# Two-layer graph network on 8 cores: one tile's row sums moved from VectorE to TensorE, and the degree chains of groups 2 and 7 put earlier in three engines' orders

## The chip, the cores and the metric

The kernel runs on the 8 cores of one Trainium2 chip. Each core runs the same program on its own view of the inputs and writes 512 of the 4096 output rows; the cores do not exchange data. The metric is the device time of the slowest core, in microseconds (us). Before the change the median of 3 runs is 388.96 us (388.27 to 389.14).

## The reference

`x` is 4096 x 256, `adj` is 4096 x 4096, all float32. Two residual layers follow each other, each on `h = relu(layernorm(x))`:

```
layer 0:  h = (h @ W1.T + b1) @ W2.T + b2
          A = adj + I;  d = rowsum(A) ** -0.5
          x = x + (d[:, None] * A * d[None, :]) @ h
layer 1:  e = rowsum(adj) ** -0.5
          x = x + relu(((e[:, None] * adj * e[None, :]) @ h) @ W + b)
```

Both layers need the sum of every row of `adj`. In layer 0 the factor `d` of a group of rows has to be there before that group's rows of `h` can enter a product.

## The kernel before

**Tiles.** The 4096 rows are 8 groups of 512. `adj` is cut into 8 x 8 tiles of 512 x 512 (1 MB each). Tile "r c" holds row group r and column group c, with the column index on the partitions. A core's own group is number 7. The core computes all 8 groups of layer 0 and only its own group of layer 1. Tiles go through 18 slots (`tiles0` to `tiles12`, `more_tiles0` to `more_tiles4`), and 13 of the 77 loads bring a tile a second time. A load into a slot waits until the last readers of the slot's earlier tile are done (line 382).

**Orders by hand.** Each engine works down a list of steps written out in the source: PE_ORDER (TensorE), DVE_ORDER (VectorE), ACT_ORDER (ScalarE), POOL_ORDER (GpSimd) and LOAD_ORDER (SyncE, which issues the DMAs). An engine takes its steps strictly in that order. Each step waits on counters (semaphores) that steps of other engines raise.

**The degree chain of group g.** `sum g c` on VectorE adds a tile to the buffer `rsum` with two instructions (lines 502 and 503). `fold g` adds the two halves into `folded` (line 509). `deg g` on TensorE multiplies `folded` with `pick_one`, which is zero but for a last column of ones, and so sums over the partitions, 2 columns wide (line 841). `degA g` on VectorE takes the sum from PSUM (lines 517 and 523). `pow0 g` and `pow1 g` on GpSimd raise it to the power -0.5 (lines 422 and 424). `d0 g` (lines 546 and 549) and `scaleU g` (line 557) on VectorE scale the group's rows of `h`, in the buffer U. From then on TensorE may use group g as an operand. `d1 g` (line 552) makes the factor of layer 1.

**Products.** Steps `erow r c`, `col r c`, `row r c` and `late r` each multiply one tile with U of group c: 16 matmuls, which are 32 records in the trace, in two halves (line 760, `multiply`). `erow`, `col` and `late` write half 0 to PSUM bank 4 and half 1 to bank 5. A VectorE or ScalarE step then adds that to `acc`: `ecopy` (line 695), `eadd` (line 533), `add` (line 573), `lateadd` (line 583). `wait_bank` lets the next step's half begin only when the same half of the step before has been read. `row r c` collects in banks 0 to 3 and needs no such read. The step kind `ones r c` is in the code as well and uses these same row banks: it multiplies a tile with `pick_one` in the place of U, 130 columns wide. No `ones` step stands in PE_ORDER before the change. Because TensorE's row sums of a group are added up in PSUM, `ones` and `deg` of one group give one total.

**Low parts.** For layer 1 the tiles of the own row are split in a high and a low part. ScalarE makes the high part (`ohi`, line 704). The low part is a subtraction, `low = tile - hi`, on GpSimd (`olo`, line 438) or VectorE (`olov`, line 613). `loop g` (line 429) on GpSimd adds the diagonal's part to `acc`. `norm g` (lines 415 and 416) makes the first layernorm's scale from the squares that `sq g` on ScalarE (line 671) has taken.

Of the kernel before, what the change touches and what calls it, by code (L numbers as in the profile page):

```python
# [36 lines left out]
PE_ORDER = """  # L50
turn 0, hidden 0, turn 1, hidden 1, turn 2, hidden 2, turn 3, hidden 3, turn 4, hidden 4, deg 0, turn 5
hidden 5, col 0 0, erow 1 0, turn 6, erow 3 0, erow 7 0, erow 4 0, erow 6 0, hidden 6, deg 1, erow 2 0
col 0 1, col 1 1, turn 7, erow 5 0, erow 2 1, hidden 7, erow 3 1, deg 2, erow 6 1, erow 5 1, erow 3 2, col 0 2
col 1 2, col 2 2, erow 5 2, erow 7 1, erow 4 1, deg 3, erow 6 2, erow 4 2, col 0 3, col 3 3, col 2 3, row 4 3
col 1 3, deg 4, row 5 3, col 1 4, col 3 4, col 0 4, row 5 4, col 2 4, deg 5, row 6 3, row 6 4, col 0 5
col 3 5, row 6 5, col 1 5, deg 6, row 7 3, col 4 5, col 1 6, col 6 6, row 7 4, bprep, col 3 6, row 7 5
row 7 6, col 0 6, col 5 6, col 2 6, erow 7 2, deg 7, col 5 5, col 4 4, col 2 5, late 0, col 4 6, turn0 0
late 2, proj 0, turn0 2, late 3, proj 2, turn0 3, late 4, proj 3, turn0 4, late 6, proj 4, turn0 6, late 1
own 0, proj 6, turn0 1, late 5, proj 1, late 7, turn0 5, own 2, proj 5, own 3, turn0 7, own 4, proj 7, own 6
own 1, own 5, own 7  # L60
"""
DVE_ORDER = """
sum 0 7, mean 0, mean 1, mean 2, sum 0 4, sum 0 1, sum 0 5, sum 0 0, mean 3, sum 0 3, mean 4, sum 0 2, mean 5
sum 0 6, fold 0, degA 0, d0 0, sum 1 1, mean 6, scaleU 0, add 0 0, d1 0, sum 1 5, sum 1 6, sum 1 3, sum 1 4
sum 1 2, sum 1 7, fold 1, sum 2 2, degA 1, d0 1, scaleU 1, mean 7, add 0 1, sum 2 6, add 1 1, sum 2 7, sum 2 3
sum 2 4, eadd 2 1, sum 2 5, fold 2, d1 1, eadd 3 1, degA 2, eadd 6 1, d0 2, scaleU 2, eadd 5 1, d1 2, sum 3 3
eadd 3 2, add 0 2, sum 3 4, add 1 2, sum 3 7, add 2 2, sum 3 5, eadd 5 2, sum 3 6, eadd 7 1, fold 3, eadd 4 1
degA 3, eadd 6 2, d0 3, scaleU 3, eadd 4 2, d1 3, sum 4 6, add 0 3, add 3 3, sum 4 7, add 2 3, sum 4 5
sum 4 4, fold 4, degA 4, add 1 3, d0 4, scaleU 4, sum 5 7, radd 4, add 1 4, add 3 4, sum 5 6, d1 4, add 0 4
sum 5 5, fold 5, add 2 4, sum 6 7, degA 5, d0 5, scaleU 5, add 0 5, radd 5, sum 6 6, d1 5, fold 6, add 3 5  # L70
degA 6, add 1 5, d0 6, scaleU 6, radd 6, add 4 5, add 1 6, add 6 6, add 3 6, sum 7 7, add 0 6, add 5 6
add 2 6, fold 7, eadd 7 2, d1 6, add 5 5, degA 7, add 4 4, d0 7, scaleU 7, add 2 5, badd, radd 7, lateadd 0
olov 0 0, add 4 6, lateadd 2, x1 0, d1 7, stats2 0, lateadd 3, x1 2, lateadd 4, stats2 2, x1 3, lateadd 6
stats2 3, ylow 0, x1 4, lateadd 1, stats2 4, ylow 2, x1 6, ylow 3, olov 3 0, lateadd 5, stats2 6, x1 1
lateadd 7, stats2 1, ylow 4, x1 5, olov 4 0, stats2 5, olov 4 1, ylow 6, olov 6 1, olov 6 0, ylow 1, x1 7
stats2 7, olov 5 0, olov 1 1, ylow 5, olov 5 1, ylow 7, olov 7 1
"""
ACT_ORDER = """
relu0 0, turned0 0, sq 0, relu0 1, ucopy 0, turned0 1, sq 1, ucopy 1, relu0 2, turned0 2, sq 2, relu0 3
ucopy 2, turned0 3, relu0 4, ucopy 3, turned0 4, sq 3, ucopy 4, relu0 5, turned0 5, ucopy 5, relu0 6, sq 4  # L80
ecopy 1 0, ecopy 3 0, turned0 6, ecopy 7 0, ecopy 4 0, ecopy 6 0, ecopy 2 0, relu0 7, sq 5, ucopy 6, turned0 7
ecopy 5 0, ucopy 7, sq 6, ohi 0 0, ohi 0 1, ohi 2 0, sq 7, ohi 2 1, b2a 0, turned 0, b2a 2, turned 2, turned 3
b2a 3, relu 0, turned 4, b2a 4, yhi 0, relu 2, turned 6, yhi 2, b2a 6, ohi 3 0, relu 3, yhi 3, turned 1
ohi 3 1, b2a 1, relu 4, b2a 5, turned 5, yhi 4, relu 6, ohi 4 0, yhi 6, ohi 4 1, b2a 7, ohi 6 0, relu 1
ohi 6 1, yhi 1, ohi 1 0, turned 7, ohi 1 1, ohi 5 0, relu 5, ohi 5 1, yhi 5, ohi 7 0, relu 7, yhi 7, ohi 7 1
"""
POOL_ORDER = """
norm 0, norm 1, pow0 0, loop 0, b1b, pow1 0, norm 2, pow0 1, pow1 1, loop 1, norm 3, norm 4, pow0 2, pow1 2
loop 2, norm 5, pow0 3, loop 3, pow1 3, pow0 4, pow1 4, loop 4, pow0 5, norm 6, pow1 5, pow0 6, loop 5, loop 6
olo 2 1, pow1 6, olo 2 0, norm 7, olo 0 1, pow0 7, ds 0, loop 7, pow1 7, b2 0, ds 2, b2 2, ds 3, norm2 0, b2 3  # L90
ds 4, norm2 2, b2 4, ds 6, norm2 3, b2 6, ds 1, norm2 4, b2 1, ds 5, olo 3 1, norm2 6, b2 5, ds 7, norm2 1
b2 7, norm2 5, olo 1 0, norm2 7, olo 7 0
"""

LOAD_ORDER = """
x 0, weights, t 0 7 17, x 1, t 0 4 16, t 0 3 15, x 2, t 0 6 14, t 0 1 13, x 3, t 0 5 12, t 0 0 11, t 0 2 10
x 4, t 3 0 9, t 1 6 8, x 5, t 7 0 7, t 1 3 6, t 1 1 5, t 6 0 4, x 6, t 1 0 3, t 1 5 2, t 1 4 1, t 4 0 0
t 1 2 17, t 1 7 11, x 7, t 2 2 3, t 2 0 9, t 2 6 7, t 2 3 0, t 5 0 11, t 2 7 4, t 2 1 9, t 2 4 13, t 3 1 5
t 2 5 4, t 6 1 11, t 5 1 9, t 3 2 13, t 3 3 4, t 5 2 5, t 3 4 11, t 3 7 9, t 3 5 13, t 7 1 10, t 3 6 17
t 4 1 9, t 6 2 3, t 4 2 5, t 4 4 10, t 4 6 9, t 4 7 3, t 4 3 5, t 4 5 15, t 5 3 4, t 5 4 3, t 5 7 0, t 5 5 5  # L100
t 2 4 6, t 5 6 4, t 6 3 0, t 6 7 1, t 1 7 11, t 6 4 16, t 7 5 3, t 6 6 6, t 6 5 1, t 7 0 0, t 7 3 16, t 2 5 12
t 7 4 1, t 7 6 2, more, t 5 7 8, t 7 7 6, t 7 2 3, t 3 7 4, xa 0, t 2 7 7, t 0 7 5, t 4 7 10, xa 2, xa 3
t 6 7 12, t 7 5 5, xa 4, t 7 3 9, xa 6, xa 1, xa 5, xa 7, t 7 1 7
"""
# [859 lines left out]
```

How the kernel before makes its waits and increments, by code:

```python
        def wait_loaded(engine, stay):  # L310
            engine.wait_ge(slot_in[stay[0]], 16 * stay[1])
# [1 line left out]
        def wait_low(engine, g, half):  # L313
            if ("olov", g, half) in nth:
                engine.wait_ge(lov_ok, nth["olov", g, half])
            else:
                engine.wait_ge(lo_ok, nth["olo", g, half])
# [1 line left out]
        def wait_multiplied(engine, g):  # L320
            if len(stays[OWN, g]) == 1:
                engine.wait_ge(unit_ps, max(unit_of[step] for step in (("row", OWN, g), ("erow", OWN, g), ("late", g))
                                            if step in unit_of and (step[0] != "late" or g == OWN)) + 2)
# [9 lines left out]
        def wait_added(engine, r, half):  # L334
            steps = [step for step in adds if step[1] == r]
            if steps:
                engine.wait_ge(add_ok, 2 * adds.index(steps[-1]) + half + 1)
# [1 line left out]
        def wait_row_read(engine, r):  # L340
            if ("acc", r) in nth:
                engine.wait_ge(acc_ok, nth["acc", r])
            elif ("radd", r) in nth:
                engine.wait_ge(radd_ok, 2 * nth["radd", r])
            else:
                engine.wait_ge(degA_ok, r + 1)
# [1 line left out]
        def wait_by_itself(engine, r, half):  # L349
            for step in by_itself[r][-1:]:
                engine.wait_ge(ecopy_ok if step[0] == "ecopy" else eadd_ok, 2 * nth[step] + half - 1)
# [1 line left out]
        @block.sync  # L354
# [34 lines left out]
                sp.wait_ge(res_ok, b + 1)  # L389
                sp.dma_start(out[b], hY[:, 1, b]).then_inc(out_st, 16)
            sp.wait_ge(out_st, 16 * QB)
```

## Time and profile before

| | |
|---|---|
| median of 3 runs | 388.96 us (388.27 to 389.14) |
| time of the profiled execution | 389.87 us |
| its span on the slowest core (core 0) | 388.3 us |
| spans of the 8 cores | 383.3 to 388.3 us |
| TensorE busy | 343.7 us (88%) |
| VectorE, ScalarE, GpSimd busy | 206.4, 106.9, 91.3 us |
| granted TensorE clock on core 0, mean | 0.955 |

The span runs from a core's first to its last instruction. A granted clock of 1.00 is TensorE's upper level (2.4 GHz), 0.50 the lower (1.2 GHz). DMA share is how busy the core's 16 DMA engines are. In a timeline row the bracket says how long the engine had been idle before and what released it.

### The profile page before, as it was taken

The page shows a single profiled execution, that of the slowest core. Times are in us where ns is not written, and L with a number is a line of the kernel's source. Part 1 is how long each engine was busy: PE and PEld are TensorE (multiplying, and loading weights), DVE is VectorE, ACT ScalarE, POOL GpSimd, SP SyncE. Part 2 cuts the span into 40 slices and gives each one's busy share as a digit, 9 for nine tenths or more (in the row PEclk, how much of TensorE's full clock was granted, in tenths as well). Part 3 has the DMA queues.
Part 4 walks back from the last instruction along what each step waited for, and adds up shares of the span by engine and source line. Part 5 has one row for each costly group of instructions (what it writes and reads, how often), then busy time and mean ns, then how long its engine had stood idle before and what let it go on. Part 6 is the DMA issues. An engine that isn't in the chain of part 4 may idle for free.

```text
span 388.3 us, 7439 instructions; the slowest of 8 cores (383.3 to 388.3 us)
## 1 busy us (share of the span) xinstructions
PE 343.7 (88%) x2634; PEld 329.9 (85%) x2634; DVE 206.4 (53%) x387; ACT 106.9 (28%) x232; POOL 91.3 (24%) x98
## 2 busy tenths in 40 slices
...
GB/s 157 320 314 323 333 328 336 320 344 327 328 334 332 291 295 281 322 351 277 312 342 341 342 268 164 208 108 130 208 186 293 3 213 43 71 164 2 0 2 56
DMA packets 14869, 90.93 MB, mean 234 GB/s; under 512 B 1776, under 2 KB 2800, under 8 KB 4976
## 3 DMA queue, kind: packets, MB, share of 16 engines
...
## 4 chain that ended last, share of the span: by engine, by line
PE 76%; DMA 14%; DVE 4%; ACT 3%; issue 2%; SPq 1%; DVEq 0%; ACTq 0%
PE ps L760 55%; DMA tiles<-adj 9%; PE ps L884 4%; PE ps L934 3%; PE ps L932 3%; PE ps L933 3%; DMA more_tiles<-adj 3%; DMA xs<-x 2%; PE ps L841 1%; PE ps L751 1%; ACT xs L671 1%; PE ps L801 1%; DVE rsum L502 1%; DVE xsum L490 1%; PE ps L871 1%
## 5 line engine op out<-in xcount | busy, mean ns | idle before, releaser
L760 PE MATMUL ps<-U,tiles 128*128 128x129 f32 (+1 forms) x1696 | 199.9, 279 | 5.0 <-DVE U L557 2.2
L760 PEld LDWEIGHTS ps<-U,tiles 128*128 128x128 f32 x1696 | 196.5, 195 | 6.1 <-issue 5.8
L704 ACT ACTIVATE hi<-tiles 128x1024 fp32r<-128x1024 f32 x16 | 16.6, 1051 | 157.1 <-PE ps L760 147.0
L573 DVE TENSOR_TENSOR acc<-acc,ps 128x258 f32<-128x258 f32 x56 | 23.2, 422 | 62.9 <-PE ps L760 62.7
L422 POOL TENSOR_TENSOR power<-degree,half_neg 128x4 f32<-128x4 f32 x8 | 8.1, 1009 | 153.5 <-DVE degree L523 153.5
L760 PE MATMUL ps<-U,more_tiles 128*128 128x129 f32 (+1 forms) x352 | 41.2, 275 | 0.1
L760 PEld LDWEIGHTS ps<-U,more_tiles 128*128 128x128 f32 x352 | 40.2, 191 | 0.5 <-issue 0.3
L751 PE MATMUL ps<-ident,hY 128*128 128x128 f32 x64 | 10.3, 314 | 27.7 <-ACT hY L666 23.9
L751 PEld LDWEIGHTS ps<-ident,hY 128*128 128x128 f32 x64 | 8.4, 162 | 28.7 <-issue 28.7
L801 PE MATMUL ps<-W1s,turned 128*128 128x128 f32 x128 | 25.3, 379 | 5.5 <-ACT turned L679 5.5
L801 PEld LDWEIGHTS ps<-W1s,turned 128*128 128x128 f32 x128 | 23.7, 286 | 7.2 <-issue 7.2
L502 DVE TENSOR_TENSOR rsum<-rsum,tiles 128x1024 f32<-128x1024 f32 x19 | 23.2, 1223 | 9.5 <-DMA tiles<-adj 8.8
L438 POOL TENSOR_TENSOR low<-tiles,hi 128x1024 fp32r<-128x1024 f32 x6 | 15.3, 2547 | 41.8 <-PE ps L760 37.1
L503 DVE TENSOR_TENSOR rsum<-rsum,tiles 128x1024 f32<-128x1024 f32 x19 | 23.3, 1225 | 2.0
L932 PE MATMUL ps<-hi,Yparts 128*128 128x512 f32 x56 | 22.5, 401 | 0.0
L934 PE MATMUL ps<-low,Yparts 128*128 128x512 f32 x56 | 21.8, 390 | 0.0
L933 PE MATMUL ps<-hi,Yparts 128*128 128x512 f32 x56 | 21.8, 389 | 0.0
L451 POOL TENSOR_TENSOR xs<-xs,rsum 128x1024 f32<-128x1024 f32 x8 | 19.0, 2377 | 11.5 <-ACT rsum L714 11.5
L714 ACT ACTIVATE rsum<-b2s,ds 128x256 f32<-128x256 f32 x32 | 13.6, 496 | 28.7 <-POOL ds L445 28.7
L533 DVE TENSOR_TENSOR acc<-acc,ps 128x260 f32<-128x260 f32 x22 | 9.2, 424 | 17.5 <-PE ps L760 17.3
L595 DVE SCALAR_TENSOR_TENSOR xs<-ps,U,xs 128x256 f32<-128x256 f32 x32 | 13.7, 479 | 6.0 <-PE ps L884 5.5
L730 ACT ACTIVATE hY<-xs,ln_bias,ln_scale 128x256 f32<-128x256 f32 x32 | 16.5, 587 | 0.0
...
## 6 DMA issues: line engine op xcount, KB each, us to landing
...
```

The costliest lines, as they stand in the source:

```text
L451: nc.gpsimd.tensor_tensor(xs[:, i % X_RING], xs[:, i % X_RING], bias2, ALU.add).then_inc(x_b2, 1)
L502: then(nc.vector.tensor_tensor(rsum[:, :, :], rsum[:, :, :], tile[:, 0:2], ALU.add))
L503: last = nc.vector.tensor_tensor(rsum[:, :, :], rsum[:, :, :], tile[:, 2:4], ALU.add)
L573: nc.vector.tensor_tensor(acc[:, at, 0:COL_ONE], acc[:, at, 0:COL_ONE], ps[:, 4 + half, 0:2 * UW].rearrange("p (b n) -> p b n", b=2)[:, :, ...
L704: nc.scalar.activation(hi[:, place], half_tile(stay[0], half)[0], ACT.Copy).then_inc(hi_ok, 1)
L730: last = nc.scalar.activation(hY[:, i % 2, b], xs[:, i % X_RING, b], ACT.Relu, bias=ln_bias[:, i % 2, b:b + 1], scale=ln_scale[:, i % 2, b ...
L751: last = nc.tensor.transpose(ps[:, bank, at:at + P], src[:, 2 * half + b, f * P:(f + 1) * P], ident[:, :])
L760: last = nc.tensor.matmul(ps[:, bank, b * UW + cols.start:b * UW + cols.stop], tile[:, j, at:at + P], operand(j), start=opens and b == 0 a ...
L801: last = nc.tensor.matmul(ps[:, BANK_H, b * HID:(b + 1) * HID], turned[:, b // 2, at:at + P], W1s[:, f], start=f == 0, stop=f == KF - 1)
L932: nc.tensor.matmul(ps[:, f, :], Yhi, high[:, j], start=first, stop=False)
L933: nc.tensor.matmul(ps[:, f, :], Ylo, high[:, j], start=False, stop=False)
L934: last = nc.tensor.matmul(ps[:, f, :], Yhi, low_half[:, j], start=False, stop=False)
```

## The change

One new step, `ones 2 5`, stands on TensorE between `erow 3 1` and `deg 2`, and `sum 2 5` is gone from VectorE: row 2's last tile is now summed by TensorE. On VectorE `degA 2` and `d0 2`, `scaleU 2` stand ahead of `eadd 3 1` and `eadd 6 1`; `d1 6` stands 10 steps earlier, behind `radd 6`; `degA 7` stands ahead of `add 5 5`, and `d0 7`, `scaleU 7` ahead of `add 4 4`. On ScalarE `sq 7` stands ahead of three `ohi`. On GpSimd `pow1 6`, `norm 7` and `pow0 7` stand ahead of the three `olo` (and `pow1 6` also ahead of `loop 5`). The loads keep their order, but the second filling of the slot of tile 2 5 now waits for `ones 2 5`. The strings are wrapped anew and 13 blank lines are gone, so every line of the code after them has a number lower by 13. Nothing but the orders differs.

The new step, as one line of PE_ORDER and its successor:

```
-col 0 1, col 1 1, turn 7, erow 5 0, erow 2 1, hidden 7, erow 3 1, deg 2, erow 6 1, erow 5 1, erow 3 2, col 0 2
+col 1 1, turn 7, erow 5 0, erow 2 1, hidden 7, erow 3 1, ones 2 5, deg 2, erow 6 1, erow 5 1, erow 3 2, col 0 2
```

**VectorE, from the second instruction of `sum 2 4` on.** Line 533 is an `eadd`, `rsum<-rsum` a sum, `rowsum` and `degree` are `degA`, `U<-degree` and what follows are `d0` and `scaleU`. Before:

```order
L503 TENSOR_TENSOR rsum<-rsum,more_tiles0 128x1024
L533 TENSOR_TENSOR acc<-acc,ps 128x260 x2
L502 TENSOR_TENSOR rsum<-rsum,tiles4 128x1024
L503 TENSOR_TENSOR rsum<-rsum,tiles4 128x1024
L509 TENSOR_TENSOR folded<-rsum 128x512
L552 SCALAR_TENSOR_TENSOR d1<-degree,power 128x4
L533 TENSOR_TENSOR acc<-acc,ps 128x260 x2
L517 TENSOR_TENSOR rowsum<-ps,acc 128x4
L523 TENSOR_SCALAR degree<-rowsum 128x4 x2
L533 TENSOR_TENSOR acc<-acc,ps 128x260 x2
L546 SCALAR_TENSOR_TENSOR U<-degree,power 128x4
```

The same place now, with the line numbers lower by 13:

```order
L490 TENSOR_TENSOR rsum<-rsum,more_tiles0 128x1024
L520 TENSOR_TENSOR acc<-acc,ps 128x260 x2
L496 TENSOR_TENSOR folded<-rsum 128x512
L539 SCALAR_TENSOR_TENSOR d1<-degree,power 128x4
L504 TENSOR_TENSOR rowsum<-ps,acc 128x4
L510 TENSOR_SCALAR degree<-rowsum 128x4 x2
L520 TENSOR_TENSOR acc<-acc,ps 128x260 x2
L533 SCALAR_TENSOR_TENSOR U<-degree,power 128x4
```

The two instructions of the sum are gone, and the `eadd` of step `erow 3 1` has moved from before `rowsum` to behind `degree`.

**VectorE, from `eadd 7 2` to `add 2 5`.** Line 573 is an `add`. Before:

```order
L533 TENSOR_TENSOR acc<-acc,ps 128x260 x2
L552 SCALAR_TENSOR_TENSOR d1<-degree,power 128x4
L573 TENSOR_TENSOR acc<-acc,ps 128x2x129 x2
L517 TENSOR_TENSOR rowsum<-ps,acc 128x4
L523 TENSOR_SCALAR degree<-rowsum 128x4 x2
L573 TENSOR_TENSOR acc<-acc,ps 128x2x129 x2
L546 SCALAR_TENSOR_TENSOR U<-degree,power 128x4
L549 TENSOR_TENSOR scale0<-U,rstd0 128x4
L557 TENSOR_TENSOR U<-U,scale0 128x4x128
L573 TENSOR_TENSOR acc<-acc,ps 128x2x129 x2
```

Now:

```order
L520 TENSOR_TENSOR acc<-acc,ps 128x260 x2
L504 TENSOR_TENSOR rowsum<-ps,acc 128x4
L510 TENSOR_SCALAR degree<-rowsum 128x4 x2
L560 TENSOR_TENSOR acc<-acc,ps 128x2x129 x2
L533 SCALAR_TENSOR_TENSOR U<-degree,power 128x4
L536 TENSOR_TENSOR scale0<-U,rstd0 128x4
L544 TENSOR_TENSOR U<-U,scale0 128x4x128
L560 TENSOR_TENSOR acc<-acc,ps 128x2x129 x4
```

The first `add` (of `col 5 5`) now stands behind `degree`, and the second (of `col 4 4`) behind all three instructions of `d0 7` and `scaleU 7`.

**GpSimd, up to `ds 0`.** `acc<-acc,U` is a `loop`, `low<-tiles,hi` an `olo`, `var` and `rstd` are `norm 7`, `power` is a `pow`. Before:

```order
L429 TENSOR_TENSOR acc<-acc,U 128x520 x2
L438 TENSOR_TENSOR low<-tiles,hi 128x1024
L424 TENSOR_TENSOR power<-degree,half_neg 128x4
L438 TENSOR_TENSOR low<-tiles,hi 128x1024
L415 TENSOR_SCALAR var<-square 128x4
L416 TENSOR_TENSOR rstd<-var,half_neg 128x4
L438 TENSOR_TENSOR low<-tiles,hi 128x1024
L422 TENSOR_TENSOR power<-degree,half_neg 128x4
L445 TENSOR_TENSOR ds<-acc,U 128x4
```

Now:

```order
L411 TENSOR_TENSOR power<-degree,half_neg 128x4
L416 TENSOR_TENSOR acc<-acc,U 128x520 x2
L402 TENSOR_SCALAR var<-square 128x4
L403 TENSOR_TENSOR rstd<-var,half_neg 128x4
L409 TENSOR_TENSOR power<-degree,half_neg 128x4
L425 TENSOR_TENSOR low<-tiles,hi 128x1024 x3
L432 TENSOR_TENSOR ds<-acc,U 128x4
```

The three `olo` now stand in one block directly behind `pow0 7`.

## Rows read from the trace of the kernel before

**Rows 1.** Spans and mean granted clock of the three slowest cores.
```profile
core 0: 388.3 us, clock 0.955
core 6: 385.7 us, clock 0.985
core 7: 387.2 us, clock 0.965
```

**Rows 2.** Waits, TensorE, core 0: us in total, times, longest (core 7's second is alike).
```profile
PE ps L841 <- DVE folded L509: 2.6, 1, 2.6
PE ps L760 <- DVE acc L573: 1.8, 1, 1.8
```

**Rows 3.** Timeline, core 0, group 2: start us, us, engine, line, operation, [idle before].
```profile
114.72 3.82 PE L760 MATMUL ps<-U,tiles 128*128 128x130 f32 x32 [0.92 <-DMA tiles<-adj]
117.48 1.23 DVE L502 TENSOR_TENSOR rsum<-rsum,tiles 128x1024 f32<-128x1024 f32 x1 [3.21 <-DMA tiles<-adj]
120.13 9.45 SPq L387 DMA_DIRECT2D tiles<-adj  x3
120.21 0.69 DVE L509 TENSOR_TENSOR folded<-rsum 128x512 f32<-128x512 f32 x1 [0.17 <-DVE rsum L503]
121.16 1.54 PE L841 MATMUL ps<-pick_one,folded 128*128 128x2 f32 x8 [2.63 <-DVE folded L509]
122.95 0.16 DVE L517 TENSOR_TENSOR rowsum<-ps,acc 128x4 f32<-128x4 f32 x1 [1.30 <-PE ps L841]
123.22 0.24 DVE L523 TENSOR_SCALAR degree<-rowsum 128x4 f32<-128x4 f32 x2
```

**Rows 4.** Timeline, TensorE alone, core 0, from the step behind `deg 2` on.
```profile
122.56 10.18 PE L760 MATMUL ps<-U,tiles 128*128 128x130 f32 x64
132.58 3.74 PE L760 MATMUL ps<-U,more_tiles 128*128 128x130 f32 x32
158.11 0.95 PE L841 MATMUL ps<-pick_one,folded 128*128 128x2 f32 x8
158.92 7.41 PE L760 MATMUL ps<-U,tiles 128*128 128x130 f32 x64
166.16 3.73 PE L760 MATMUL ps<-U,more_tiles 128*128 128x129 f32 x32
```

**Rows 5.** Stretches, core 0: us, busy of PE, PEld, DVE, ACT, POOL, PEclk, DMA share, GB/s.
```profile
114.00:118.50 4.50, 3.78 (x32) 3.65 (x32) 1.29 (x2) 2.45 (x9) 0.00 (x0) 1.00 0.99 331
124.00:128.00 4.00, 4.00 (x20) 4.00 (x20) 0.42 (x1) 0.00 (x0) 1.58 (x2) 0.50 1.03 332
280.30:284.00 3.70, 3.70 (x33) 3.70 (x34) 0.89 (x5) 0.00 (x0) 3.70 (x3) 1.00 0.59 248
```

**Rows 6.** Timeline, TensorE alone, core 7, around `deg 2` and near 210 us.
```profile
113.22 3.82 PE L760 MATMUL ps<-U,tiles 128*128 128x130 f32 x32 [0.42 <-DVE acc L533]
120.17 1.02 PE L841 MATMUL ps<-pick_one,folded 128*128 128x2 f32 x8 [3.13 <-DVE folded L509]
121.06 9.06 PE L760 MATMUL ps<-U,tiles 128*128 128x130 f32 x64
129.96 3.74 PE L760 MATMUL ps<-U,more_tiles 128*128 128x130 f32 x32
...
210.49 3.82 PE L760 MATMUL ps<-U,more_tiles 128*128 128x130 f32 x32 [1.43 <-DMA more_tiles<-adj]
```

**Rows 7.** Timeline, core 0, group 7.
```profile
273.81 0.95 PE L841 MATMUL ps<-pick_one,folded 128*128 128x2 f32 x8
274.12 2.35 POOL L438 TENSOR_TENSOR low<-tiles,hi 128x1024 fp32r<-128x1024 f32 x1 [37.12 <-PE ps L760]
274.62 3.82 PE L760 MATMUL ps<-U,tiles 128*128 128x129 f32 x32
277.43 2.34 POOL L438 TENSOR_TENSOR low<-tiles,hi 128x1024 fp32r<-128x1024 f32 x1
277.56 2.23 DVE L552 SCALAR_TENSOR_TENSOR d<-degree,power 128x4 f32<-128x4 f32 x1 [2.98 <-POOL power L424]
279.71 0.74 DVE L573 TENSOR_TENSOR acc<-acc,ps 128x258 f32<-128x258 f32 x2
280.27 14.54 PE L760 MATMUL ps<-U,tiles 128*128 128x129 f32 x128 [1.82 <-DVE acc L573]
283.48 1.01 POOL L422 TENSOR_TENSOR power<-degree,half_neg 128x4 f32<-128x4 f32 x1
285.00 0.16 DVE L549 TENSOR_TENSOR scale<-U,rstd 128x4 f32<-128x4 f32 x1 [0.17 <-DVE U L546]
285.33 0.69 DVE L557 TENSOR_TENSOR U<-U,scale 128x512 f32<-128x512 f32 x1 [0.17 <-DVE scale L549]
291.81 1.22 DVE L613 TENSOR_TENSOR low<-tiles,hi 128x1024 fp32r<-128x1024 f32 x1
292.04 1.05 POOL L445 TENSOR_TENSOR ds<-acc,U 128x4 f32<-128x4 f32 x1 [7.55 <-DVE acc L583]
```

More of the change, by code:

```diff
@@ L51 @@
 turn 0, hidden 0, turn 1, hidden 1, turn 2, hidden 2, turn 3, hidden 3, turn 4, hidden 4, deg 0, turn 5
-hidden 5, col 0 0, erow 1 0, turn 6, erow 3 0, erow 7 0, erow 4 0, erow 6 0, hidden 6, deg 1, erow 2 0
-col 0 1, col 1 1, turn 7, erow 5 0, erow 2 1, hidden 7, erow 3 1, deg 2, erow 6 1, erow 5 1, erow 3 2, col 0 2
+hidden 5, col 0 0, erow 1 0, turn 6, erow 3 0, erow 7 0, erow 4 0, erow 6 0, hidden 6, deg 1, erow 2 0, col 0 1
+col 1 1, turn 7, erow 5 0, erow 2 1, hidden 7, erow 3 1, ones 2 5, deg 2, erow 6 1, erow 5 1, erow 3 2, col 0 2
 col 1 2, col 2 2, erow 5 2, erow 7 1, erow 4 1, deg 3, erow 6 2, erow 4 2, col 0 3, col 3 3, col 2 3, row 4 3
[L55 to L60, printed above, removed]
+col 1 3, deg 4, row 5 3, col 1 4, col 3 4, col 0 4, row 5 4, col 2 4, deg 5, row 6 3, row 6 4, col 0 5, col 3 5
+row 6 5, col 1 5, deg 6, row 7 3, col 4 5, col 1 6, col 6 6, row 7 4, bprep, col 3 6, row 7 5, row 7 6, col 0 6
+col 5 6, col 2 6, erow 7 2, deg 7, col 5 5, col 4 4, col 2 5, late 0, col 4 6, turn0 0, late 2, proj 0, turn0 2
+late 3, proj 2, turn0 3, late 4, proj 3, turn0 4, late 6, proj 4, turn0 6, late 1, own 0, proj 6, turn0 1
+late 5, proj 1, late 7, turn0 5, own 2, proj 5, own 3, turn0 7, own 4, proj 7, own 6, own 1, own 5, own 7
 """
@@ L65 @@
 sum 1 2, sum 1 7, fold 1, sum 2 2, degA 1, d0 1, scaleU 1, mean 7, add 0 1, sum 2 6, add 1 1, sum 2 7, sum 2 3
[L66 to L74, printed above, removed]
@@ L75 @@
-lateadd 7, stats2 1, ylow 4, x1 5, olov 4 0, stats2 5, olov 4 1, ylow 6, olov 6 1, olov 6 0, ylow 1, x1 7
-stats2 7, olov 5 0, olov 1 1, ylow 5, olov 5 1, ylow 7, olov 7 1
+sum 2 4, eadd 2 1, fold 2, d1 1, degA 2, eadd 3 1, d0 2, scaleU 2, eadd 6 1, eadd 5 1, d1 2, sum 3 3, eadd 3 2
+add 0 2, sum 3 4, add 1 2, sum 3 7, add 2 2, sum 3 5, eadd 5 2, sum 3 6, eadd 7 1, fold 3, eadd 4 1, degA 3
+eadd 6 2, d0 3, scaleU 3, eadd 4 2, d1 3, sum 4 6, add 0 3, add 3 3, sum 4 7, add 2 3, sum 4 5, sum 4 4, fold 4
```

46 lines of the change are left out of this document (27 added, 19 removed).

## The prediction

> **What bounds the kernel now.** I read the spans of the cores first [rows 1]: core 0 is the slowest (388.3 us), core 7 is 1.1 us behind it, so the time follows whichever of the two is later. Then TensorE's waits [rows 2]. After 114.72 us core 0's TensorE stands still for only two stretches worth a term: 2.63 us before `deg 2`, where it waits for `folded`, and 1.82 us near 279 us, where it waits for an `add` to empty its PSUM bank. Outside of these it multiplies almost without a gap to the end, so whatever a change adds to or takes from TensorE's own line moves the end by as much. The change aims at both waits, and core 7 has them too: 3.13 us at the first [rows 6], and the same row as core 0 for the second [rows 2].
>
> A third loss stands beside the first. Behind `deg 2` two tiles take 132.58 - 122.56 = 10.02 us; the same form of work behind `deg 3` takes 166.16 - 158.92 = 7.24 us [rows 4]. The granted clock says why: 0.50 from 124 to 128 us, 1.00 before the wait [rows 5]. That is the lower of TensorE's two levels (1.2 GHz), and what came before it was the stop of 2.63 us and the `deg`. The 1.82 us stop near 279 us was followed by a clock of 1.00 [rows 5], the 0.92 us stop at 114 us as well [rows 3, 5].
>
> **Group 2 (`ones 2 5`, `degA 2` ahead of `eadd 3 1`).** Removed from VectorE: two instructions of 1.23 us behind the landing of tile 2 5, seen at 117.48 [rows 3]. Added on TensorE: 16 matmuls, 32 records, at full clock half of 7.24 us, 3.62 us [rows 4]; say 3.58, the pitch without the modelled tail of the last record. `erow 3 1` runs from 114.72, the next step can start at about 118.53 (121.16 less the 2.63 of idling) [rows 3], and the tile is there a microsecond earlier, so `ones` runs from 118.53 to 122.1. `fold 2` is long done by then, its last input being `sum 2 4`. `deg 2`, 0.81 us at full clock (158.92 - 158.11 [rows 4]), ends at 122.9. Before, the step behind it started at 122.56. So the extra tile costs only 0.35 us by itself, and since TensorE does not stop ahead of `deg`, the clock should stay up.
>
> But VectorE now sits in `degA 2`, waiting for that `deg 2`, and `eadd 3 1` is queued behind it. `erow 6 1`, the next step on TensorE, needs the bank that `eadd 3 1` reads. Before, it was read while TensorE waited, for nothing. Now: `rowsum` starts 0.24 us after `deg` (122.95 against 121.16 + 1.54 [rows 3]), so at 123.15; the `degree` pair 0.27 later, with 0.24 of its own; then one `eadd` half of 0.42 us as line 573 has it (two in 0.74 [rows 7]), ending at 124.05; TensorE follows 0.14 us behind such an instruction (279.71 + 0.42 = 280.13, then 280.27 [rows 7]). `erow 6 1` starts at 124.2, a new stop of 1.3 us. Its two tiles at full clock end at 124.2 + 7.24 = 131.4, where before it was 132.58. **Core 0 gains 1.2 us.**
>
> On core 7 the same sum starts from 117.04 (120.17 - 3.13): `ones` to 120.6, `deg` to 121.4, the stop of 1.3 to 122.7, two tiles to 129.95, against 129.96 before [rows 6]. It gains nothing; there the low clock had cost 1.7 us (129.96 - 121.06 = 8.9 against 7.24), on core 0 2.8. Core 6, the third in order, ends 1.5 us before core 7 [rows 1], so a core that loses some tenths here stays behind these two.
>
> The load of tile 3 3 into the slot now waits for `ones 2 5` (122.1) instead of the sum, which released it at 120.13 [rows 3]. The DMA queue is still full then, with a share of 1.03 until 128 us [rows 5], so this costs a few tenths of DMA time, hidden by the readers of 3 3, which come much later. Core 7 waits 1.43 us for a tile at 210 us [rows 6]. A TensorE that is earlier or later by some tenths can win or lose them in that wait. I take it as +-0.5 us and put it in the range.
>
> **Group 7.** `d1 6` no longer waits for `pow1 6` behind an `olo`; today it starts at 277.56 and is held 2.23 us instead of some 0.16, until GpSimd's subtraction of 277.43 ends, and the `add` of `col 5 5` stands behind it. That is the whole 1.82 us stop [rows 7]. In the same time base (shifts of group 2 left out), `deg 7` ends at 274.76, `degA 7` is done 0.75 later, 275.5, `pow0 7` takes 1.01 and ends at 276.65. `col 5 5` is not delayed: its halves end at 276.67 and 278.46 and the `add` halves take 0.42 behind each, to 279.04. So `col 4 4` starts at 278.45 and ends at 282.05, 1.82 us earlier than today. The stop is gone from here.
>
> What is late next: `add 4 4` is now behind `d0 7` and `scaleU 7`, and `pow0 7` releases not only these but, on GpSimd itself, three `olo` of 2.34 us each, back to back: 276.65 to 279.0, to 281.4, to 283.8. The row to read is the 277.56 one: a VectorE instruction with both inputs in SBUF does not run beside such a subtraction; it starts when that ends. The other way round, `ds` on GpSimd took 1.05 us, until VectorE's `low` subtraction (both inputs in SBUF) was through [rows 7]. The `add` instructions read PSUM and are not held. After the `add` halves, `d0 7`'s first instruction is ready at 279.0, just as the first `olo` ends. Its result takes 0.17 us to release line 549 [rows 7]; by then the second `olo` is running, so 549 gets through at 281.4 and 557 behind the third at 283.8, ending at 284.4. If GpSimd wins at 279.0, the three are pushed back by one each and 557 ends at 284.5: the same. Then half 0 of `add 4 4`, 0.42 less an overlap of 0.1, and 0.14: TensorE starts `col 2 5` at 284.9 where it was ready at 282.05. **A stop of 2.85 us for one of 1.82: 1.0 us lost.**
>
> The Trainium skill, page "SBUF — State Buffer", section "Who interferes with whom" and the list above it, says that the port pair that VectorE and GpSimd share is an exclusive lock, held for a whole instruction, and that VectorE instructions with two SBUF inputs take part. By this rule the two TENSOR_TENSOR instructions (549, 557) are held like the 552 of the rows, which is what the sum above does; the rows hold only a SCALAR_TENSOR_TENSOR, and by them alone a rival stays open, priced below.
>
> The clock: a stop of 2.85 us lies with those of 2.63 and 3.13, behind which the clock went to 0.50, and not with 1.82, behind which it stayed [rows 3, 5 to 7]. Those stops had a `deg` of little work behind them, this one has not. So it will fall on most cores but not on all, and it costs then what it cost core 7, **1.7 us** (bounds: 0 and core 0's 2.8). With two slow cores it is enough that one of them falls.
>
> `sq 7`, `norm 7` and `pow1 6` earlier cost nothing: GpSimd has been idle for 37 us when its first `olo` starts [rows 7], and ScalarE, which feeds `norm 7`, has as little to do there. `d1 6` earlier runs in VectorE's slack.
>
> **The sum**, against the profiled execution (389.87 us, of which span 388.3): core 0: -1.2 + 1.0 + 1.7 = +1.5, span 389.8. Core 7: 0.0 + 1.0 + 1.7 = +2.7, span 389.9. The later one is +1.6, time 391.5. The median of the runs shown is 0.9 below the profiled execution: 388.96 + 1.6 = 390.6. I say 390.5.
>
> **Rivals.**
> A. *The clock does not fall at group 7.* Then core 0 ends at 388.1, core 7 at 388.2: 388.8, no change. For: no row shows a bare stop of 2.85 us. Against: the sizes above.
> B. *The clock also falls at group 2*, since the new 1.3 us stop and the 0.8 us `deg` come together. For: this little work has followed all earlier falls. Against: the sum, 2.1 us, is smaller than any that led to one. +1.7: 392.2.
> C. *Only the SCALAR_TENSOR_TENSOR is held*, the faster case. Place: 281.4 to 283.8. If lines 549 and 557 pass beside an `olo`, 557 ends between 280.3 (first instruction through at 279.0) and 282.5 (behind the second `olo`), `add 4 4` gets its bank free at latest at 283.0, and the stop is 0 to 0.95. Group 7 then gives -1.8 to -0.9 and no low clock: 388.3 - 1.2 - 0.9 = 386.2 for core 0, 387.2 - 0.9 = 386.3 for core 7, so 387.0, or 386.1 with no stop. It decides where the bank is free before 283.9: there the stop is no longer than today's. For: no TENSOR_TENSOR of VectorE is seen held. Against: `ds`, held by one.
> D. *The change does not do what it says at group 2*: tile 2 5 lands later than `erow 3 1` ends on a slow core. The row shows it a microsecond ahead; folded into the range.
>
> **Chances.** Forecast (390.5, its own range 389.8 to 391.6) 0.45; A 0.21; B 0.11; C 0.23. A change within 0.2% (+-0.8 us) can't be told from none here. Slower takes the forecast and B, less 0.01: 0.55. Same takes most of A and the edge of the forecast: 0.21. Faster is C and the edge of A: 0.24. The range, 386.9 to 392.3, leaves out the better half of C and the worst of B, 2 in 10.
>
> **What would show it.** Group 2: a stop on TensorE of about 1.3 us behind `deg 2`, ended by an `eadd`, clock 1.00 from 114 us on, and the third step behind it (`erow 3 2`) 1.2 us earlier on core 0. Group 7: no stop ahead of `col 4 4`; one of about 2.9 us ahead of `col 2 5`, ended by an `add`; lines 549 and 557 of before longer by 2 us each, each ending with an `olo`; a stretch at 0.50 behind it. The forecast is wrong if those lines keep 0.16 and 0.69 us, or if the clock stays at 1.00 behind the longer stop.

## The result and the profile after

The changed kernel takes 391.99 us (median of 6 runs, 391.04 to 393.54), the kernel before 389.1 in the same comparison. The ratio is 1.0085, with a 95% interval of 1.006 to 1.0109: slower by 2.9 us by the medians, 3.3 by the ratio. The prediction said slower by 1.6 (390.5). The direction was right, the size was half of what was measured.

The spans of the changed kernel, the view of [rows 1]:

```profile
core 0: 387.4 us, clock 0.982
...
core 5: 388.7 us, clock 0.956
core 6: 389.5 us, clock 0.947
core 7: 387.8 us, clock 0.964
```

Core 6 is now the slowest, and core 0 has become *shorter* than in [rows 1] (388.3). Over the 8 cores the mean span went from 385.5 to 388.6. So there is a rise of 3.1 us on the mean core, and one of only 1.2 on the slowest (388.3 to 389.5). Core 0 was 1.8 us ahead before any step that the change moved had run: its `erow 3 1`, which started at 114.72 us before [rows 3], behind a wait for a tile, starts at 112.98 now. On the mean of the 8 cores the end of that step did not shift (116.9 us in both), so this is scatter between two executions and not the change. Comparing the two slowest cores of two profiled executions hides most of the change. By that comparison (389.87 us before, 391.04 after, the profiled executions' own times) the forecast of 391.5 would even look a little high.

TensorE's waits on core 6 after 105 us, the view of [rows 2] (us in total, times, longest):

```profile
PE ps L747 <- DVE acc L560: 3.0, 1, 3.0
PE ps L747 <- DVE acc L520: 2.3, 3, 1.3
PE ps L747 <- DMA tiles<-adj: 1.1, 1, 1.1
```

The wait for `folded` is gone and so is the 1.8 us wait for the `add`. A wait of 1.3 for an `eadd` (line 520) and one of 3.0 for an `add` (line 560) stand in their place. The timeline of core 6 after the change, to set beside [rows 3, 7] (start, us, engine, line, operation, [idle before]):

```profile
115.95 3.74 PE L747 MATMUL ps<-pick_one,tiles 128*128 128x130 f32 x32
119.52 0.95 PE L828 MATMUL ps<-pick_one,folded 128*128 128x2 f32 x8
120.98 0.24 DVE L510 TENSOR_SCALAR degree<-rowsum 128x4 f32<-128x4 f32 x2
121.19 0.76 DVE L520 TENSOR_TENSOR acc<-acc,ps 128x260 f32<-128x260 f32 x2
121.76 9.05 PE L747 MATMUL ps<-U,tiles 128*128 128x130 f32 x64 [1.29 <-DVE acc L520]
...
275.06 6.97 POOL L425 TENSOR_TENSOR low<-tiles,hi 128x1024 fp32r<-128x1024 f32 x3
277.45 2.30 DVE L533 SCALAR_TENSOR_TENSOR U<-degree,power 128x4 f32<-128x4 f32 x1
279.92 2.12 DVE L536 TENSOR_TENSOR scale<-U,rstd 128x4 f32<-128x4 f32 x1 [0.17 <-DVE U L533]
282.22 0.69 DVE L544 TENSOR_TENSOR U<-U,scale 128x512 f32<-128x512 f32 x1 [0.17 <-DVE scale L536]
282.83 0.75 DVE L560 TENSOR_TENSOR acc<-acc,ps 128x258 f32<-128x258 f32 x2
283.39 12.43 PE L747 MATMUL ps<-U,tiles 128*128 128x129 f32 x96 [2.95 <-DVE acc L560]
```

Group 2: the new step runs at the pitch foretold (115.95 to 119.52 is 3.57), `deg` follows without a wait, and the stop behind it is 1.29. But the two tiles after it take 9.05 us here. The sum had them at full clock: 7.24 us from start to next start, which is 7.40 in such a row, with the tail of the last record. The same place on core 0, TensorE alone:

```profile
122.38 7.40 PE L747 MATMUL ps<-U,tiles 128*128 128x130 f32 x64 [1.29 <-DVE acc L520]
129.62 2.62 PE L747 MATMUL ps<-U,more_tiles 128*128 128x130 f32 x22
```

The waits are the same and the speeds are not. The stretches tell why; in the view of [rows 5], core 6 behind `deg 2`, then core 6 and core 5 behind the 2.9 us stop:

```profile
123.00:127.00 4.00, 4.00 (x25) 4.00 (x24) 1.12 (x2) 0.00 (x0) 2.85 (x4) 0.62 1.05 381
...
284.00:288.00 4.00, 4.00 (x27) 4.00 (x27) 0.42 (x1) 0.00 (x0) 0.00 (x0) 0.69 0.95 280
...
285.00:288.00 3.00, 3.00 (x29) 3.00 (x28) 0.42 (x1) 0.00 (x0) 0.00 (x0) 1.00 0.99 223
```

TensorE is busy all through in each. On core 6 the granted clock (0.62 and 0.69) is a mean of both levels, since a part of the stretch ran at 1.2 GHz; on core 5 it stayed at 2.4 GHz. At group 2 the clock fell on 2 of the 8 cores (3 and 6), at group 7 on all but core 5.

**Two stretches.** To compare kernels I cut each core's trace at the ends of TensorE's steps. The *group 2 stretch* runs from the end of `erow 3 1` to the end of half 0 of `erow 3 2`. The *group 7 stretch* runs from half 0 of `col 5 5` to half 1 of `late 0`. Between and behind them nothing changed: from the end of `erow 3 2` to that of `row 7 3` 97.8 us before and 97.9 after, on to the end of `col 5 5` 44.2 and 44.2, from `late 0` to the end of the span 97.1 and 97.1 (means of 8 cores). The first of the three holds the wait for a tile near 210 us [rows 6]. It moved the mean by about 0.1 us, though single cores took from 97.2 to 99.4 there, before as well as after. The group 7 stretch was 14.57 on every core before and 17.06 after (15.68 on core 5, 17.02 to 17.33 on the others). The group 2 stretch was 14.95 before, from 14.16 to 16.00; it is 15.25 now, 14.84 on six cores and 16.49 on two. So on the mean core of these two executions group 7 adds 2.5 us and group 2 adds 0.3.

### The profile page after: what moved, and what is told of

Its sections match the earlier page's. It is cut to its first block, busy times and chain, and to the rows that moved or that the text cites. A ratio compares the mean times of both kernels' runs of the same rounds, so it can differ in the third digit from the quotient of the medians.

```text
span 389.5 us, 7499 instructions; the slowest of 8 cores (387.4 to 389.5 us)
## 1 busy us (share of the span) xinstructions
PE 347.6 (89%) x2666; PEld 333.8 (86%) x2666; DVE 205.1 (53%) x385; ACT 107.0 (27%) x232; POOL 91.8 (24%) x98
## 4 chain that ended last, share of the span: by engine, by line
PE 81%; DMA 8%; DVE 4%; ACT 3%; issue 3%; SPq 1%; DVEq 0%; ACTq 0%
PE ps L747 57%; DMA more_tiles<-adj 5%; PE ps L871 4%; PE ps L788 3%; PE ps L921 3%; PE ps L919 3%; PE ps L920 3%; DMA tiles<-adj 3%; PE ps L738 2%; PE ps L828 1%; ACT hY L653 1%; PE ps L858 1%; PE ps L753 1%; DVE rsum L489 1%; DVE xsum L477 1%
## 5 line engine op out<-in xcount | busy, mean ns | idle before, releaser
L738 PE MATMUL ps<-ident,hY 128*128 128x128 f32 x64 | 12.0, 348 | 26.3 <-ACT hY L653 20.9
L738 PEld LDWEIGHTS ps<-ident,hY 128*128 128x128 f32 x64 | 9.8, 181 | 27.3 <-issue 27.3
L489 DVE TENSOR_TENSOR rsum<-rsum,tiles 128x1024 f32<-128x1024 f32 x18 | 22.0, 1222 | 5.1 <-DMA tiles<-adj 4.4
L490 DVE TENSOR_TENSOR rsum<-rsum,tiles 128x1024 f32<-128x1024 f32 x18 | 22.1, 1225 | 1.9
```

The costliest lines, as they stand in the source:

```text
L489: then(nc.vector.tensor_tensor(rsum[:, :, :], rsum[:, :, :], tile[:, 0:2], ALU.add))
L490: last = nc.vector.tensor_tensor(rsum[:, :, :], rsum[:, :, :], tile[:, 2:4], ALU.add)
L738: last = nc.tensor.transpose(ps[:, bank, at:at + P], src[:, 2 * half + b, f * P:(f + 1) * P], ident[:, :])
```

## The experiments

Each kernel ran beside the kernel before on the same chip: experiments 1 to 4 on one (before: 386.76 us), 5 to 8 on a second (386.36) and 9 to 11 on a third (386.51). The chip of the result above was another, or ran slower by 2.5 us; ratios allow for that.

**1. Group 2 alone.** `ones 2 5` and the two VectorE moves of that group. TensorE's and VectorE's order:

```diff
-... hidden 7, erow 3 1, deg 2, erow 6 1, ...
+... hidden 7, erow 3 1, ones 2 5, deg 2, erow 6 1, ...
-eadd 2 1, sum 2 5, fold 2, d1 1, eadd 3 1, degA 2, eadd 6 1, d0 2, scaleU 2, ...
+eadd 2 1, fold 2, d1 1, degA 2, eadd 3 1, d0 2, scaleU 2, eadd 6 1, ...
```

> Only the group 2 part of the change (the ones step, degA 2 and d0 2 earlier); group 7 as before. Theory M: the forecast took group 2's gain from the one core whose clock had been low longest; over all 8 cores the stretch from the end of erow 3 1 to the first half of erow 3 2 gets 0.3 us longer on the mean (14.95 to 15.25 us), so the median rises by 0 to 0.7 us. Theory S: the forecast's own term holds, the slowest core gains and the median falls by 0.5 to 1.2 us. Both expect a stop of TensorE of 1.3 us behind deg 2, ended by an eadd.

Measured: 387.81 us, ratio 1.0033 (1.0014 to 1.0052): 1.3 us lost by the ratio. Theory M had 0 to 0.7 lost and theory S a gain of 0.5 to 1.2, so S is out. M has the direction, and its upper edge lies just within the interval (0.5 to 2.0). The stretch is 14.84 or 14.85 on five cores and 16.49 or 16.50 on three. One of the three, TensorE alone on core 1:

```profile
118.87 0.95 PE L840 MATMUL ps<-pick_one,folded 128*128 128x2 f32 x8
121.11 9.05 PE L759 MATMUL ps<-U,tiles 128*128 128x130 f32 x64 [1.29 <-DVE acc L532]
```

The same 1.29 us stop as in the changed kernel, and the low clock behind it.

**2. Group 7 alone**: all moves of `d1 6`, `degA 7`, `d0 7`, `scaleU 7`, `sq 7`, `pow1 6`, `norm 7` and `pow0 7`, group 2 as before. VectorE's and GpSimd's order:

```diff
-eadd 7 2, d1 6, add 5 5, degA 7, add 4 4, d0 7, scaleU 7, add 2 5, ...
+eadd 7 2, degA 7, add 5 5, d0 7, scaleU 7, add 4 4, add 2 5, ...
-loop 6, olo 2 1, pow1 6, olo 2 0, norm 7, olo 0 1, pow0 7, ds 0, ...
+loop 6, norm 7, pow0 7, olo 2 1, olo 2 0, olo 0 1, ds 0, ...
```

> Only the group 7 part of the change (VectorE, ScalarE, GpSimd); group 2 as before. Theory M: nearly the whole loss sits here, the stop ahead of col 2 5 is 2.9 us and the clock falls on most cores, +2.3 to +2.8 us on the median. A rival, that the two parts make each other worse (the loss of 2.9 us comes only with both), expects +1.0 to +1.7 here.

Measured: 388.57 us, ratio 1.0055 (1.0033 to 1.0077): 2.1 us lost, which lies between the ranges of the two theories and within error of both. The stretch rose from 14.57 to 17.26, with the clock fallen on all 8 cores (17.02 to 17.35). That is 2.7 us, as theory M has it.

This trace also holds the *unchanged* group 2 eight times more, and shows what I had not allowed for. TensorE alone, on core 0 and then on core 4:

```profile
116.45 1.37 PE L841 MATMUL ps<-pick_one,folded 128*128 128x2 f32 x8 [2.43 <-DVE folded L509]
117.68 10.36 PE L760 MATMUL ps<-U,tiles 128*128 128x130 f32 x64
127.88 3.75 PE L760 MATMUL ps<-U,more_tiles 128*128 128x130 f32 x32
...
116.05 1.02 PE L841 MATMUL ps<-pick_one,folded 128*128 128x2 f32 x8 [0.89 <-DVE folded L509]
116.93 7.41 PE L760 MATMUL ps<-U,tiles 128*128 128x130 f32 x64
124.18 3.74 PE L760 MATMUL ps<-U,more_tiles 128*128 128x130 f32 x32
```

Core 0 looks like core 0 of [rows 3, 4]: a wait of 2.43 and a low clock. Core 4 waits 0.89 us and keeps the full clock. Its stretch is 10.97 us, core 0's 15.81.

**3. Group 2 with `eadd 3 1` left ahead of `degA 2`**, which takes the 1.3 us stop away and keeps the `ones` step:

```diff
-... fold 2, d1 1, degA 2, eadd 3 1, d0 2, scaleU 2, eadd 6 1, ...
+... fold 2, d1 1, eadd 3 1, degA 2, d0 2, scaleU 2, eadd 6 1, ...
```

> The ones step on TensorE with sum 2 5 gone, but eadd 3 1 left ahead of degA 2; group 7 as before. If the 1.3 us stop comes from eadd 3 1 being queued behind degA 2, it is gone, TensorE runs through from erow 3 1 to erow 3 2 at a clock of 1.00 in about 13.5 us on every core, and the median falls by 1.0 to 1.6 us. If the extra tile costs its 3.6 us somewhere else (a later load of tile 3 3, a wait near 210 us), the gain is below 0.5 us.

Measured: 385.46 us, ratio 0.9981 (0.9959 to 1.0003): a gain of 0.7 us that is not clear of the noise, and less than the 1.0 to 1.6 expected. The timeline of its core 0:

```profile
118.96 0.95 PE L840 MATMUL ps<-pick_one,folded 128*128 128x2 f32 x8
119.77 3.83 PE L759 MATMUL ps<-U,tiles 128*128 128x130 f32 x32
...
123.20 0.99 DVE L532 TENSOR_TENSOR acc<-acc,ps 128x260 f32<-128x260 f32 x2
...
123.77 3.82 PE L759 MATMUL ps<-U,tiles 128*128 128x130 f32 x32 [0.17 <-DVE acc L532]
```

No stop behind `deg`, 0.17 before the next step, and the stretch is 13.82 or 13.83 on all 8 cores: no fall of the clock. So the 1.3 us stop comes from the place of one `eadd`. The same holds in experiment 5; without the stop the clock fell on none of these 16 cores.

**4. Group 7 with `add 4 4` left ahead of `d0 7`**, everything else of that group as changed:

```diff
-eadd 7 2, degA 7, add 5 5, d0 7, scaleU 7, add 4 4, add 2 5, ...
+eadd 7 2, degA 7, add 5 5, add 4 4, d0 7, scaleU 7, add 2 5, ...
```

> The group 7 part of the change but with add 4 4 left ahead of d0 7 and scaleU 7; group 2 as before. If the stop ahead of col 2 5 comes from add 4 4 being queued behind the three instructions that GpSimd's subtractions hold, there is no stop at either place, col 5 5 to late 0 takes 12.8 us instead of 14.6, and the median falls by 1.6 to 1.9 us, though the three instructions are held as long as after the change. If the subtractions hold TensorE's bank in another way, a stop of over 1 us stays and the gain is below 0.8 us.

Measured: 384.49 us, ratio 0.9946 (0.9924 to 0.9967): 2.1 us gained, somewhat more than the 1.6 to 1.9 expected. The stretch is 12.51 on all cores. Its core 0:

```profile
269.54 18.11 PE L760 MATMUL ps<-U,tiles 128*128 128x129 f32 x160
...
271.55 6.98 POOL L438 TENSOR_TENSOR low<-tiles,hi 128x1024 fp32r<-128x1024 f32 x3
...
277.51 1.03 DVE L546 SCALAR_TENSOR_TENSOR U<-degree,power 128x4 f32<-128x4 f32 x1
278.72 0.16 DVE L549 TENSOR_TENSOR scale<-U,rstd 128x4 f32<-128x4 f32 x1 [0.17 <-DVE U L546]
```

TensorE runs 160 records without a gap. The three `olo` are back to back as in the changed kernel. `d0 7` still waits until the last of them ends (271.55 + 6.98 = 278.53, and 277.51 + 1.03 = 278.54), but the `add` that TensorE needs by then has gone ahead of it. `d0 7` is held for less time than expected, since it comes later; the line 549 instruction, which starts after the last `olo`, takes 0.16.

**5. Both repairs together**, experiment 4 with the `ones` step and group 2 as in experiment 3:

```diff
-... erow 3 1, deg 2, erow 6 1, ...
+... erow 3 1, ones 2 5, deg 2, erow 6 1, ...
-... eadd 2 1, sum 2 5, fold 2, d1 1, eadd 3 1, degA 2, eadd 6 1, d0 2, scaleU 2, ...
+... eadd 2 1, fold 2, d1 1, eadd 3 1, degA 2, d0 2, scaleU 2, eadd 6 1, ...
```

> The whole change but with eadd 3 1 left ahead of degA 2 and add 4 4 left ahead of d0 7. If the two stops were all that the change cost, both are gone and the two gains add up: -0.7 (eadd first alone) and -2.1 us (add first alone), together -2.4 to -3.2 us on the median. If the ones step is worth nothing once the rest is right, it lies at -1.7 to -2.3 us, like the group 7 part alone.

Measured: 384.16 us, ratio 0.9951 (0.9934 to 0.9967): 1.9 us gained. The two gains do not add up; it is the same as experiment 4 without any `ones` step. So moving the tile's row sum to TensorE is worth nothing that can be measured, even with its stop removed. Its group 2 stretch of 13.83 stands against a mean of 14.1 for the old code.

**6. One `olo` ahead of `pow0 7`**, with experiment 2's other moves, so that two and not three hold VectorE:

```diff
-loop 6, norm 7, pow0 7, olo 2 1, olo 2 0, olo 0 1, ds 0, ...
+loop 6, norm 7, olo 0 1, pow0 7, olo 2 1, olo 2 0, ds 0, ...
```

> The group 7 part of the change, with one of the three subtractions (olo 0 1) ahead of pow0 7 instead of behind it; group 2 as before. If VectorE's three instructions are held by the block of three subtractions, the block of two lets the last one through 2.3 us earlier: the stop ahead of col 2 5 is 0.5 to 0.9 us instead of 2.9, the clock stays at 1.00 there, col 5 5 to late 0 takes 13.2 to 13.6 us, and the median is 0.9 to 1.4 us below before. If the stop comes from add 4 4 standing behind d0 7 and scaleU 7 as such, it stays near 2.9 us and the median is 1.8 us above before.

Measured: 385.73 us, ratio 0.9983 (0.9964 to 1.0002): 0.7 us less, not clear of the noise, where 0.9 to 1.4 was expected. Its core 0:

```profile
270.48 4.66 POOL L438 TENSOR_TENSOR low<-tiles,hi 128x1024 fp32r<-128x1024 f32 x2
...
272.87 2.29 DVE L546 SCALAR_TENSOR_TENSOR U<-degree,power 128x4 f32<-128x4 f32 x1
275.34 0.16 DVE L549 TENSOR_TENSOR scale<-U,rstd 128x4 f32<-128x4 f32 x1 [0.17 <-DVE U L546]
275.67 0.69 DVE L557 TENSOR_TENSOR U<-U,scale 128x512 f32<-128x512 f32 x1 [0.17 <-DVE scale L549]
...
276.84 7.39 PE L760 MATMUL ps<-U,tiles 128*128 128x129 f32 x64 [0.99 <-DVE acc L573]
```

One instruction is held less. The stop falls from 2.9 to 0.99, where 0.5 to 0.9 was expected; the clock stays up on all cores, and the stretch is 13.73. That settles what held line 549 in the changed kernel. The instruction, its operands and VectorE's order are the same in both, and the third `olo` behind the other two is what went.

**7. Experiment 2 with 12 filler matmuls ahead of `col 2 5`.** They multiply the identity with itself into unused PSUM columns and compute nothing that is needed, so that the stop is there for the data but not for the clock:

```diff
-... deg 7, col 5 5, col 4 4, col 2 5, late 0, ...
+... deg 7, col 5 5, col 4 4, warm 12, col 2 5, late 0, ...
```

> The group 7 part of the change, with 12 matmuls that compute nothing needed (identity by identity into an unused part of a bank, about 0.22 us each) on TensorE ahead of col 2 5. They fill the stop of 2.9 us and do not shorten it. If the fall of the clock costs 1.7 us behind it, col 5 5 to late 0 takes 15.6 to 15.8 us on all cores instead of 17.0 to 17.3, and the median is 0.7 to 1.2 us above before instead of 1.8. If the clock is of no account, it stays at 1.8.

Measured: 387.83 us, ratio 1.004 (1.002 to 1.0061): 1.5 us lost (0.8 to 2.4). That is too wide to tell the 0.7 to 1.2 expected from the 1.8 of the other case; the stretch tells them apart. The filler takes 2.84 us, a stop of 0.29 is left, and the clock stays up:

```profile
278.68 2.84 PE L824 MATMUL ps<-ident 128*128 128x128 f32 x24
281.81 10.40 PE L759 MATMUL ps<-U,tiles 128*128 128x129 f32 x91 [0.29 <-DVE acc L572]
```

The stretch is 15.69 to 15.72 on all cores, as expected. It equals the 15.68 of core 5 of the changed kernel, where the clock did not fall. So of experiment 2's 2.7 us in this stretch, 1.1 is the longer stop (15.69 - 14.57) and 1.6 the clock (17.26 - 15.69).

**8. The kernel before with 10 filler matmuls ahead of `deg 2`**, nothing else:

```diff
-... hidden 7, erow 3 1, deg 2, erow 6 1, ...
+... hidden 7, erow 3 1, warm 10, deg 2, erow 6 1, ...
```

> The kernel before with 10 such matmuls (about 2.2 us) on TensorE ahead of deg 2, nothing else. Where TensorE waits 2.2 us or more for folded they cost nothing and the clock behind them stays up (1.7 to 2.8 us gained); where it waits only 0.5 us they cost 1.7 us. If the wait is as long on all cores as in the first profile of before (2.3 to 3.1 us), erow 3 1 to erow 3 2 takes about 13.6 us on all cores and the median falls by 1.5 us or more. If it differs from core to core and run to run (0.4 to 2.8 us, as the last runs show), the stretch lies between 12.8 and 13.9 us and the median moves by -0.8 to +0.3 us.

Measured: 384.78 us, ratio 0.997 (0.9949 to 0.999), 1.2 us gained. The stretch falls to 12.44 (12.08 to 13.26), below the 12.8 to 13.9 that I expected where the wait differs from core to core, and the gain is larger than the 0.8 at most that went with it. Its core 0:

```profile
115.08 2.39 PE L824 MATMUL ps<-ident 128*128 128x128 f32 x20
117.32 0.95 PE L840 MATMUL ps<-pick_one,folded 128*128 128x2 f32 x8
118.13 7.41 PE L759 MATMUL ps<-U,tiles 128*128 128x130 f32 x64
```

The fillers fill the wait for `folded` and shorten nothing. What they give back is the clock.

**9. Experiment 4 with the filler of experiment 8**, without the `ones` step. Against experiment 4:

```diff
-... hidden 7, erow 3 1, deg 2, erow 6 1, ...
+... hidden 7, erow 3 1, warm 10, deg 2, erow 6 1, ...
```

> The group 7 part with add 4 4 left ahead of d0 7, and the 10 filler matmuls ahead of deg 2; no ones step. The two effects lie at different places of TensorE's line, so they should add up: -1.5 (filler) and -2.1 us (add first), -3.2 to -3.9 us on the median. If the time saved at group 2 is given back to the wait for tiles near 210 us, it lies at -2.1 to -2.6.

Measured: 382.95 us (382.31 to 384.07, 6 runs), ratio 0.9914 (0.9891 to 0.9938). It beats the kernel before by 3.3 us by the ratio, as expected, and the changed kernel by more. The stretches, 12.55 and 12.51, are 1.5 and 2.1 below the old code's, together 3.6.

**10 and 11. The changed kernel and the kernel before, once more** beside each other, with no edit:

> The changed kernel once more, on the chip of the experiments. If the two parts do not touch each other, it loses the sum of what each lost alone, 1.1 and 1.8 to 2.1 us, so +2.6 to +3.4 us on the median, with the stretch from erow 3 1 to erow 3 2 at 14.84 or 16.49 us. The forecast's own sum, +1.5 us, would be 1.2 to 1.8.

> The kernel before, profiled a second time, to see whether its first profile was typical at group 2. If the wait for folded differs from execution to execution, TensorE's wait ahead of deg 2 lies anywhere from 0.4 to 3 us over the 8 cores and erow 3 1 to erow 3 2 has a mean near 13.9 us; if the first profile was typical, all cores wait 2.3 to 3.1 us and the mean is 14.9 to 15.0.

Measured: the changed kernel takes 390.73 us there, ratio 1.011 (1.0078 to 1.0141): 4.3 us lost. That is more than the 2.6 to 3.4 expected and than experiments 1 and 2 together (1.3 + 2.1 = 3.4), though within the intervals. The trace shows a source: the clock fell at group 2 on 7 of 8 cores (stretch 16.49 or 16.50; mean 16.29), where experiment 1 had 3. At group 7 it fell on 6 of 8 (mean 16.90). The kernel before had stretches of 14.21 (13.21 to 15.64) and 14.57 in its profiled execution of 386.45 us. Its waits for `folded` were 1.48 to 2.74 us: they do differ from execution to execution, though here by less than I had expected (0.4 to 3, mean stretch near 13.9).

## Why the prediction missed, step by step

**Group 2: the failed step.** For core 0 and core 7 of the profiled execution the sum came out. Core 0's stretch was 16.00 and became 14.84, a gain of 1.2; core 7's was 14.87 and became 14.84. The failed step is "Core 0 gains 1.2 us" and "It gains nothing" taken as what the edit is worth. The new code's stretch hardly depends on the data's arrival: over three traces it is 14.84 to 14.85 or 16.49 to 16.50. The old code's does, and I read it on the cores that ended last. Six traces hold the old code at group 2 (before twice, experiments 2, 4, 6 and 7), 48 core records. Their waits for `folded` run from 0.72 to 3.34 us, their stretches from 10.80 to 16.29. The means of the traces are 14.95, 14.21, 14.16, 13.56, 13.57 and 14.08, together 14.09; the trace I read was the longest of the six. Without a wait and a fall of the clock the stretch is 10.08 (10.80 - 0.72, core 0 of experiment 4). At full clock the new code adds 4.8 to that on every core (14.84 - 10.08), nearly all of it the `ones` step of 3.58 and the stop of 1.29. It saves 4.0 on average (14.09 - 10.08), the waits and the falls behind them. That is 0.75 lost, before any fall of the clock in the new code, where I had 0 to 1.2 gained.

**Group 2: the clock.** "Since TensorE does not stop ahead of `deg`, the clock should stay up" failed on half of the cores: 2 of 8, 3 of 8 and 7 of 8 in the three traces with that code, 12 of 24, at 1.65 us each (16.49 - 14.84), 0.8 on average. That is rival B, to which I gave 0.11. My ground against it was that its sum of 2.1 us was smaller than any that had led to a fall, and that rested on two cores of one trace. The 48 records of the old code show more. All six waits of 0.72 to 1.42 us left the clock up. Of the 42 waits of 1.46 us or more, 39 were followed by a fall, which cost 1.6 to 3.3 us, and three were not: one of 1.47 us, and two as long as 2.54 and 2.62 us (core 4 of experiment 4, core 5 of experiment 7), whose stretches of 12.62 and 12.70 are 10.08 and the wait. So a fall behind a wait half as long as the 2.63 and 3.13 that I had read was to be seen in other executions, and the length of a wait alone does not decide it.

Together that is 0.75 + 0.8 = 1.6 by the stretches (15.67, the mean of 15.25, 15.46 and 16.29, less 14.09), and 1.3 by the time of experiment 1. The prediction had -1.2 on one core and 0.0 on the other. B's number, 392.2, lies beside the measured 391.99, but not for B's reason alone: that gives half of the 1.6, and the mean wait gives the other half.

**"A core that loses some tenths here stays behind these two"**: wrong for the same reason. Core 6 had a stretch of 14.21 before and has 16.49 now, 2.3 us more, and it came to the front. Core 0, in turn, is no longer last, since it was 1.8 us ahead of its earlier self when group 2 began. Which core ends last differs from execution to execution, so an edit's price is that of the mean core and of its spread.

**Group 7: path and size held, one sign did not.** The stop ahead of `col 4 4` is gone; one of 2.9 to 3.0 us stands ahead of `col 2 5` (foretold 2.85). The sum let the first of the three VectorE instructions through and had lines 549 and 557 held, and named these two as the sign. On all 24 cores of the three traces with that code (the changed kernel twice, and experiment 2) it was the first and the second that were held, lines 546 and 549 of before: lines 533 and 536 took 2.30 and 2.12 us on core 6, and line 544, the old 557, kept its 0.69. GpSimd began its second `olo` first. The prediction had that as its other case, with the same end of the three, so the stop did not change by it. The clock fell "on most cores but not on all": 7 of 8, 8 of 8 and 6 of 8. The price of a fall is 1.65 (17.33 - 15.68), which I had as 1.7, and the sum of 2.7 measures 2.5 in the stretch of the changed kernel and 2.7 in that of experiment 2; the time of experiment 2 gave 2.1 (1.3 to 3.0). That the fall of the clock would come "on most cores" was inferred from two waits that had a `deg` behind them; it came true, and the two long waits without a fall show that those rows alone did not ensure it.

**Rivals.** A (clock stays at group 7) falls: 21 of 24 cores fell. C falls: line 536 is a TENSOR_TENSOR with both inputs in SBUF and was held until an `olo` ended (279.92 + 2.12 = 282.04, beside 275.06 + 6.97 = 282.03), and experiment 6 freed it by taking that `olo` away. The Trainium skill's page "SBUF — State Buffer", section "Who interferes with whom", makes the port pair shared by VectorE and GpSimd an exclusive lock; by that rule, the trace agrees. D did not occur: on none of the 8 cores did TensorE stop between `erow 3 1` and `ones`.

**What stays open.** The same 1.29 us stop in the same code was followed by a low clock on 12 of 24 cores. What differs between those cores was not found, nor why two waits of 2.5 and 2.6 us left the clock up; the 7 of 8 came on the third chip, and whether the chip matters was not tried. Nor was it tried whether a single filler beside the 1.3 us stop is enough, or which of experiment 4's moves took the old stop of 1.82 us away; by the rows of before it is the place of `d1 6` and `pow1 6`, but they were not moved alone.
